# Minus the row maximum seeded into the score banks by ScalarE, with exp and row sums per head pair

### What does this kernel compute?

```python
# S = 2048 tokens, H = 16 heads, q and k of 128 + 64 numbers a head
scores = jnp.einsum('bhqd,bhkd->bhqk', qs, ks_) * scale
causal = jnp.tril(jnp.ones((s, s), dtype=bool))
scores = jnp.where(causal, scores, jnp.finfo(scores.dtype).min)
attn = jax.nn.softmax(scores, axis=-1)
out = jnp.einsum('bhqk,bhkd->bhqd', attn, v)
```

### Which lines change?

ScalarE copies minus the maximum, widened to all partitions, into the score banks ahead of the scores, for both heads of a pair with one instruction (`seed`). The three score products then add to what stands in the bank (`start=False`); the fourth matmul, `Dm`, the transposes of the maxima and VectorE's `shift` are gone. Minus the maximum is widened by a matmul whose stationary operand is the row maximum (bfloat16) broadcast over 128 columns, against minus the identity (`spread`), and VectorE copies it to SBUF (`widen`), now for every pair and head. The maximum is rounded to bfloat16, as `Dm` was before. Exp and the sums of GpSimd take both heads in one instruction of up to 1024 columns; the score ring is two bank pairs (four banks as before) and the ring of exp results four pairs (as much memory as before). The last two P*V steps of a pair are done within the first two key tiles of the next pair, and the copy of the finished pair (`values_out`) comes after that pair's second exp. Four zero matmuls at the start of each stage (`prime`) open the score banks.

```diff
-ST_RING, MX_RING, P_RING = 4, 2, 8
+ST_RING, MX_RING, P_RING = 2, 2, 4
...
         def spread_slots(qc):
-            return (units(qc) + 3, units(qc) + 5) if qc >= SHIFT_FROM else ()
+            return units(qc) // 2 + 3, units(qc) + 2
...
             def add_up(qc, p, half):
-                KT = TC * (qc + 1)
-                n0 = first_unit(qc) + p * units(qc)
+                KT = tiles_of(qc)
+                n0 = first_kt(qc) + p * KT
+                acc = Pacc[:, half]
                 pool.wait_ge(l_done, qc * NP + p + 1)
                 for kt in range(1, KT):
                     c0 = max(kt - TC * qc, 0) * P
-                    for s in range(2):
-                        n, i = n0 + 2 * kt + s, 2 * kt + s
-                        pool.wait_ge(exp_done, CR_EXP + n + 1)
-                        acc = Pacc[:, half, s, :]
-                        if kt == 1:
-                            ins = nc.gpsimd.tensor_tensor(acc[:, c0:], Pr[:, s, c0:], Pr[:, i, c0:], ALU.add)
-                            if c0:
-                                ins = nc.gpsimd.tensor_copy(acc[:, 0:c0], Pr[:, s, 0:c0])
-                            ins.then_inc(sum_done, 1 + 2 * s)
-                        else:
-                            pool.wait_ge(sum_done, CR_SUM + n - 1)
-                            nc.gpsimd.tensor_tensor(acc[:, c0:], acc[:, c0:], Pr[:, i % P_RING, c0:],
-                                                    ALU.add).then_inc(sum_done, 1)
+                    pool.wait_ge(exp_done, CR_EXP + n0 + kt + 1)
+                    if kt == 1:
+                        ins = nc.gpsimd.tensor_tensor(acc[:, :, c0:], Pr[:, 0, :, c0:], Pr[:, 1, :, c0:], ALU.add)
+                        if c0:
+                            ins = nc.gpsimd.tensor_copy(acc[:, :, 0:c0], Pr[:, 0, :, 0:c0])
+                        ins.then_inc(sum_done, 2)
+                    else:
+                        pool.wait_ge(sum_done, CR_SUM + n0 + kt)
+                        nc.gpsimd.tensor_tensor(acc[:, :, c0:], acc[:, :, c0:], Pr[:, kt % P_RING, :, c0:],
+                                                ALU.add).then_inc(sum_done, 1)
...
-            def scores_to_probs(qc, p):
-                KT = TC * (qc + 1)
-                n0 = first_unit(qc) + p * units(qc)
-                cuts = (KT, KT + 6)
-                for i in range(2 * KT):
-                    n = n0 + i
-                    c0 = max(i // 2 - TC * qc, 0) * P
-                    if i % 2 == 0 or qc < SHIFT_FROM:
-                        act.wait_ge(st_ready, n + 1)
-                    else:
-                        act.wait_ge(shifted, shifts(qc, p) + i // 2 + 1)
+            def seed(qc, p, kt, odd):
+                if kt >= tiles_of(qc):
+                    p, kt, odd = p + 1, kt - tiles_of(qc), 1 - odd
+                if kt == 0:
+                    act.wait_ge(wide_done, 2 * (qc * NP + p) + 2)
+                c0, bk = max(kt - TC * qc, 0) * P, 2 * (kt % ST_RING)
+                act.wait_ge(exp_done, CR_EXP - ST_RING + first_kt(qc) + p * tiles_of(qc) + kt + 1)
+                copy(ps[:, bk:bk + 2, c0:], minus_m[:, odd, :, c0:]).then_inc(seeded, 1)
+            def values_out(qc, p):
+                act.wait_ge(pv_done, CR_PV + first_kt(qc) + (p + 1) * tiles_of(qc))
+                copy(OT[:, bass.ds(p * CQ, CQ)], ps[:, BK_O, :]).then_inc(o_free, 1)
+            def scores_to_probs(qc, p, odd, ahead=True, behind=True):
+                KT = tiles_of(qc)
+                n0 = first_kt(qc) + p * KT
+                cuts = (KT // 2, KT - 5)
+                for kt in range(KT):
+                    n = n0 + kt
+                    c0 = max(kt - TC * qc, 0) * P
+                    act.wait_ge(st_ready, n + 1)
                     act.wait_ge(pv_done, n + 1)
                     act.wait_ge(sum_done, n + 1)
-                    nc.scalar.activation(Pr[:, i % P_RING, c0:], ps[:, i % ST_RING, c0:], ACT.Exp,
-                                         scale=SM_SCALE).then_inc(exp_done, 1)
-                    if qc == NC - 1 and i in cuts:
-                        cut_expert(p, cuts.index(i))
-                act.wait_ge(pv_done, CR_PV + n0 + 2 * KT)
-                copy(OT[:, bass.ds(p * CQ, CQ)], ps[:, BK_O, :]).then_inc(o_free, 1)
+                    nc.scalar.activation(Pr[:, kt % P_RING, :, c0:], ps[:, 2 * (kt % ST_RING):2 * (kt % ST_RING) + 2, c0:],
+                                         ACT.Exp, scale=SM_SCALE).then_inc(exp_done, 1)
+                    if ahead or kt < KT - ST_RING:
+                        seed(qc, p, kt + ST_RING, odd)
+                    if kt == LAG - 1 and behind:
+                        values_out(qc, p - 1)
+                    if qc == NC - 1 and kt in cuts:
+                        cut_expert(p, cuts.index(kt))
...
-                with act.Fori(0, NP) as p:
-                    scores_to_probs(qc, p)
+                act.wait_ge(primed, qc + 1)
+                for kt in range(ST_RING):
+                    seed(qc, 0, kt, 0)
+                scores_to_probs(qc, 0, 0, behind=False)
+                with act.Fori(0, NP // 2 - 1) as i:
+                    scores_to_probs(qc, 2 * i + 1, 1)
+                    scores_to_probs(qc, 2 * i + 2, 0)
+                scores_to_probs(qc, NP - 1, 1, ahead=False)
+                values_out(qc, NP - 1)
...
-            def subtrahend(qc, p, s):
-                k = (qc * NP + p) * 2 + s
-                dve.wait_ge(mt_ready, k + 1)
-                rows = ps[0:TC, BK_M, s * P:(s + 1) * P].unsqueeze(1).broadcast_to([TC, TC, P])
-                V.tensor_tensor(Dm[0:TC, p % 2, s, :].rearrange("p (j q) -> p j q", j=TC), rows, negblk,
-                                ALU.mult).then_inc(d_ready, 1)
...
-            def widen(qc, p, h):
-                dve.wait_ge(wide_ready, spreads(qc, p) + h + 1)
-                V.tensor_copy(minus_m[:, p % 2, h * CQ // 2:(h + 1) * CQ // 2],
-                              ps[:, BK_M, CQ // 2:]).then_inc(wide_done, 1)
-            def shift(qc, p, kt):
-                c0 = max(kt - TC * qc, 0) * P
-                i = 2 * kt + 1
-                if kt == 0:
-                    dve.wait_ge(wide_done, spreads(qc, p + 1))
-                dve.wait_ge(st_ready, first_unit(qc) + p * units(qc) + i + 1)
-                V.tensor_tensor(ps[:, i % ST_RING, c0:], ps[:, i % ST_RING, c0:], minus_m[:, p % 2, c0:],
-                                ALU.add).then_inc(shifted, 1)
+            def widen(qc, p, s):
+                dve.wait_ge(wide_ready, 2 * (qc * NP + p) + s + 1)
+                V.tensor_copy(minus_m[:, p % 2, s, :], ps[:, BK_M, :]).then_inc(wide_done, 1)
             def pair(qc, p, ahead=True, sums=None):
-                KT, U = TC * (qc + 1), units(qc)
-                slot = 0
-                def between():
-                    nonlocal slot
-                    if ahead:
-                        if slot < U:
+                KT, U = tiles_of(qc), units(qc)
+                for kt in range(KT):
+                    for slot in range(3 * kt, 3 * kt + 3):
+                        if ahead and slot < U:
                             maxima(qc, p + 1, slot)
-                        if slot == U // 2 + 2:
-                            subtrahend(qc, p + 1, 0)
-                        if slot == U + 1:
-                            subtrahend(qc, p + 1, 1)
-                        if slot in spread_slots(qc):
+                        if ahead and slot in spread_slots(qc):
                             widen(qc, p + 1, spread_slots(qc).index(slot))
-                    if slot == U // 4 + 1 and sums is not None:
-                        part_sums(qc, sums)
-                    slot += 1
-                for kt in range(KT):
-                    between()
-                    if qc >= SHIFT_FROM:
-                        shift(qc, p, kt)
-                    between()
-                    between()
+                        if slot == U // 4 + 1 and sums is not None:
+                            part_sums(qc, sums)
                     if qc == NC - 1 and kt in (KT - 6, KT - 3):
                         cut_expert(p, int(kt == KT - 3))
...
+                def prime():
+                    for b in range(2 * ST_RING):
+                        ins = T.matmul(ps[:, b, :], zerob, c16[:, 0:CQ], start=True, stop=True)
+                    ins.then_inc(primed, 1)
                 def max_unit(p, j):
                     s, i4, kc = j // (U // 2), j % (U // 2) // (qc + 1), j % (qc + 1)
                     w = CQ if kc < qc else P * (i4 + 1)
-                    b = 4 + j % MX_RING
+                    b = BK_X + j % MX_RING
...
-                def turn_max(p, s):
-                    k = (qc * NP + p) * 2 + s
+                def spread(p, s):
+                    k = 2 * (qc * NP + p) + s
                     pe.wait_ge(m_ready, k + 1)
-                    if qc or s or not isinstance(p, int) or p:
-                        pe.wait_ge(d_ready, k)
```

(164 more changed lines are left out.)

13 lines of the change are left out of this document (4 added, 9 removed).

### What did one profiled run look like?

How to read it: one execution, slowest core, us unless ns; L and a number is a source line. 1 busy time by engine, 2 the same in 40 slices (tenths; PEclk the granted TensorE clock), 3 DMA queues, 4 the chain that set the end, 5 groups by cost and what they waited for, 6 DMA issues and landing times.

```text
span 1484.4 us, 26542 instructions
## 1 busy us (share of the span) xinstructions
PE 1299.4 (88%) x7260; PEld 634.1 (43%) x7261; DVE 935.3 (63%) x2026; ACT 644.3 (43%) x1321; POOL 851.6 (57%) x900
## 2 busy tenths in 40 slices
PE   3989988899999789999999979999999999868830
PEld 2544564344446423333334632333333333647620
DVE  5555557654534777777663687767777683565536
ACT  3553535244443514444444432444444445347632
POOL 0073426566662747777777364778777778225535
PEclk9999999799999969999999977999999999979975
DMA  8000000000000000000000000000000000046754
GB/s 276 1 1 0 0 15 29 1 0 0 0 0 15 29 1 1 0 0 0 0 0 15 29 22 11 22 21 11 11 21 21 21 11 11 15 112 189 194 143 131
DMA packets 42931, 51.26 MB, mean 35 GB/s; under 512 B 5824, under 2 KB 39744, under 8 KB 42432
## 3 DMA queue, kind: packets, MB, share of 16 engines
q1 hardware_dynamic: 36816, 37.37, 8.1%
q0 software_dynamic: 4864, 10.51, 3.2%
q10 hardware_dynamic: 1200, 2.75, 0.6%
HBM read 35.78 MB, written 14.83 MB: 34 GB/s over the span
## 4 chain that ended last, share of the span: by engine, by line
PE 69%; DVE 13%; issue 6%; POOL 5%; DMA 3%; ACT 3%; DVEq 0%; POOLq 0%; SPq 0%; ACTq 0%
PE ps L1386 17%; PE ps L1202 10%; PE ps L1333 9%; PE ps L1203 9%; PE ps L1204 9%; PE ps L1362 5%; DVE mxp L834 4%; PE ps L1478 2%; DMA B<-xn_rows,tok_i 2%; POOL C L404 1%; DMA B<-in_L_attn_x 1%; POOL A L411 1%; PE ps L1462 1%; POOL C L408 1%; PE ps L1364 1%
## 5 line engine op out<-in xcount | busy, mean ns | idle before, releaser
L395 POOL TENSOR_TENSOR D<-D,B 128x512 f32<-128x512 f32 (+3 forms) x512 | 551.6, 1094 | 118.4 <-ACT B L525 112.7
L525 ACT ACTIVATE B<-ps 128x512 f32<-128x512 f32 (+3 forms) x640 | 335.0, 533 | 530.5 <-DVE ps L854 209.5
L834 DVE TENSOR_REDUCE mxp<-ps 128x1 f32<-128x512 f32 (+3 forms) x640 | 378.5, 605 | 190.6 <-PE ps L1333 130.0
L1386 PE MATMUL ps<-B,kv 128*64 128x512 f32 (+3 forms) x1280 | 290.1, 549 | 0.0
L1333 PE MATMUL ps<-KTh,A 128*128 128x512 f16 (+3 forms) x640 | 233.5, 378 | 27.9 <-DVE mxp L834 18.5
L1202 PE MATMUL ps<-A,KTh 128*128 (+3 forms) x640 | 225.8, 353 | 2.7 <-issue 2.3
L1203 PE MATMUL ps<-A,KTh 128*128 (+3 forms) x640 | 224.6, 351 | 0.0
L1204 PE MATMUL ps<-A,KTl 128*128 (+3 forms) x640 | 223.9, 350 | 0.0
L854 DVE TENSOR_TENSOR ps<-ps,D 128x512 f32<-128x512 f32 x224 | 143.2, 639 | 92.2 <-PE ps L1364 54.9
L388 POOL TENSOR_TENSOR D<-B 128x512 f32<-128x512 f32 (+1 forms) x64 | 76.3, 1199 | 195.8 <-ACT B L525 195.8
L1333 PEld LDWEIGHTS ps<-KTh,A 128*128 (+1 forms) x640 | 62.9, 99 | 227.7 <-issue 118.6
(11 more groups left out here) (209 smaller groups left out, 1793.3 us busy)
## 6 DMA issues: line engine op xcount, KB each, us to landing
results<-B SPq DMA_DIRECT2D x64, 128.0 KB
B<-in_L_attn_x SPq DMA_DIRECT2D x8, 512.0 KB, 4.0
xnTl<-in_L_ffn_experts_gate_up SPq DMA_DIRECT2D x16, 256.0 KB, 2.8
A<-in_L_attn_wq SPq DMA_DIRECT2D x1, 3072.0 KB, 26.0
D<-in_L_attn_wo SPq DMA_DIRECT2D x1, 2048.0 KB, 31.0
xn_rows<-B SPq DMA_DIRECT2D x4, 512.0 KB, 3.0
x_rows<-B SPq DMA_DIRECT2D x4, 512.0 KB, 4.1
xnTl<-in_L_ffn_experts_down SPq DMA_DIRECT2D x16, 128.0 KB, 2.5
```

The source lines that it names most:

```text
L395: nc.gpsimd.tensor_tensor(acc[:, c0:], acc[:, c0:], Pr[:, i % P_RING, c0:], ALU.add).then_inc(sum_done, 1)
L525: nc.scalar.activation(Pr[:, i % P_RING, c0:], ps[:, i % ST_RING, c0:], ACT.Exp, scale=SM_SCALE).then_inc(exp_done, 1)
L834: V.tensor_reduce(mxp[:, s, i4, kc:kc + 1], ps[:, 4 + j % MX_RING, 0:w], AX.X, ALU.max).then_inc(mx_free, 1)
L1386: T.matmul(ps[LORA * s:LORA * (s + 1), BK_O, c0:], kv[:, kt, 0:LORA], Pr[:, i % P_RING, c0:], start=(kt == 0), stop=(kt == KT - 1)).then_i ...
```

### How fast was the old version?

| | before |
|---|---|
| time, median of 3 runs | 1482.45 us (1481.38 to 1483.08) |
| span of the profiled execution | 1484.4 us |
| TensorE (PE) busy | 1299.4 us, 88% |
| VectorE (DVE) busy | 935.3 us, 63% |
| ScalarE (ACT) busy | 644.3 us, 43% |
| GpSimd (POOL) busy | 851.6 us, 57% |
| chain that ended last, by engine | PE 69%, DVE 13%, issue 6%, POOL 5%, DMA 3%, ACT 3% |

### Faster or slower?

Faster: a run takes 3.0% less time than it did.

The changed kernel took 1438.55 us (median of 4 runs, 1437.48 to 1441.16), the kernel before 1482.53 us beside it (4 runs). The ratio is 0.9703, with a 95% interval of 0.9689 to 0.9717: faster by 44 us. The span of the profiled execution fell by 48.7 us, from 1484.4 to 1435.7 us. That is more than the 44 us, because the kernel before was profiled in an execution whose span alone (1484.4 us) is longer than any of its timed runs (1483.08 us at most), while the changed kernel was profiled in its fastest one (1437.48 us).

What follows compares the result with a forecast made beforehand. TensorE was taken to set the time in the attention stages. Terms for matmul, shifts, added work, pair waits, first stage and stage starts: 75 + 8 - 10 - 15 - 13 - 4 = 41 us saved, thus 1441 us, range 1412 to 1470.

Steps and rivals of the forecast that it cites:

- The step that TensorE bounds the attention stages and that the matmul's time comes off: Attention stages: TensorE sets the time, and dropping the fourth score matmul's 176,128 columns saves 75 us.
- The step that VectorE, freed of its 143 us of shifts, would keep TensorE waiting less: Maxima scores: of the 18.5 us they wait for VectorE, perhaps 8 us go once its shifts are gone.
- The added work of TensorE: TensorE: 128-column matmuls per head and pair plus sixteen priming matmuls, 64 x 0.27 + 3.5 us, less 11 us: net 10 us.
- The step that exp, seed and the pair's copy stand in a row before the next pair's first P*V: Pair boundaries: new waits of 0.6 us a pair for 24 pairs, costing 15 us.
- The step that in the first stage the last spread, its copy and a seed lie open: First stage: this 2.4 us row is covered by only 0.8 us; 1.6 us for 8 pairs, costing 13 us.
- The last term: Stage starts: each is 1 us longer, costing 4 us in the sum.
- The ScalarE step: ScalarE: 1.04 us per 1024-element seed; exp plus seed 2.2 us per key tile, under TensorE's 3.0 or just under 2.3 us.
- The strongest way to slower: Two bank pairs: ScalarE or the scores-exp-seed loop binds, 3.0 us a key tile, about 1500 us; slower overall given 0.09.

### Why was the prediction right, and where its terms were off?

The prediction was 1441 us (1412 to 1470), and the changed kernel took 1438.55 us. The attention runs in four stages with 4, 8, 12 and 16 key tiles, each with eight pairs of heads. The main cause of the gain is that the fourth matmul of every score block is gone from TensorE, which is the engine that sets the time. With a matmul of zeros of the same width put back in its place, and nothing else changed, the kernel took 1506.53 us in place of 1438.55: that matmul is worth 68 us, more than the whole gain of 44 us. The rest of the change costs 24 us net. Exp and row sums in one instruction for both heads were not taken apart from that rest; no run shows what they do by themselves.

The step that TensorE bounds the attention stages and that the matmul's time comes off was right, but at 75 us it was sized somewhat too large: 68 us were measured. In the first stage, where TensorE waits for maxima and for seeds anyway, a pair gave 0.70 us in place of 1.07; in the three others 2.75, 2.10 and 2.96 us of the 2.77, 2.24 and 3.09 us that the columns make at full rate.

The step that VectorE, freed of its 143 us of shifts, would keep TensorE waiting less was right, but at 8 us it was sized too small. With the shifts taken out of the kernel before and the fourth matmul in their place, that kernel took 1503.01 us in place of 1484.18 us; a pair of the third stage took 1.21 us less and one of the fourth 1.12 us less than with the added matmul work on top: 18.6 us of waits in all. The 8 us had been taken from a list of waits (18.5 us of maxima scores behind VectorE), which counts idle time after the modelled ends of matmuls. Of these 18.5 us only 3.6 stood within the pairs of the third and fourth stage, where the shifts were, and those went; 5.6 us stood within the pairs of the first stage, where it is 7.0 us now. Starts show more than the list: 0.75 us from the fourth matmul to the next where 0.22 us would do, and the list put only 0.36 us of it down as idle.

The added work of TensorE, predicted at a net 10 us, came out at 10.4. The spreads now take 0.63, 0.44, 0.45 and 0.64 us a pair in the four stages, 17.3 us in all as was estimated for them, against 0.23, 0.31, 0.54 and 0.55 us for the transposes and spreads before, 13.0 us where 11 were estimated: 4.2 us more over 32 pairs. The sixteen priming matmuls took not the 3.5 us that were estimated at full clock but 1.7, 1.7, 1.2 and 1.7 us by stage (from the first of them to the next kind of work), 6.2 us. So the spreads that went saved 2 us more than was estimated, and the priming cost 2.7 us more. The priming matmuls of the fourth stage in the kernel after:

```profile
854.00 1.89 PE L1308 MATMUL ps<-c 128*128 128x512 bf16 x4 [1.42 <-DVE A L828]
```

and the window of 2 us that holds them (busy us and count of PE, PEld, DVE, ACT, POOL; then PEclk, the DMA share and GB/s):

```profile
854.00:856.00 2.00, 2.00 (x5) 0.73 (x6) 0.00 (x0) 0.00 (x0) 1.56 (x2) 0.50 0.02 1
```

TensorE had been idle for 1.42 us just before, and the granted clock of the window is 0.50, the lower level of 1.2 GHz; it had already been 0.50 in the 2 us ahead of it. The Trainium skill, on the page TensorE: Matmul & The Clock Gate, under Wait — 56ns, not 53.3ns?, gives 426.7 ns from start to start for 512 columns on a cold array and 215.7 ns on a warm one. By that, an estimate for four is 1.7 us cold; the trace agrees, with 1.68 us from the first priming matmul to the first maxima scores.

The step that exp, seed and the pair's copy stand in a row before the next pair's first P*V was right as a mechanism, but too large at 0.6 us a pair, 15 us. With the last two P*V steps put back into their own pair the pairs of the second, third and fourth stage took 0.12, 0.17 and 0.50 us less, 6.3 us in all, and the kernel took 1436.61 us. The wait for the copy is only 0.17 us a pair in the third and fourth stage, as other work of TensorE stands in front of that P*V step. The moved steps cost more by themselves, which the prediction had not counted: the three narrow P*V steps standing apart take 1.75 us where the same three in one run take 1.45 us, and two more matmuls a pair stand ahead of a P*V step, where 0.31 us pass in place of 0.22. Part of that comes back, since without P*V at the start of a pair the maxima scores wait for VectorE (in the third stage they start 0.39 and 0.35 us after the matmul ahead in place of 0.22 us). Moving P*V into the next pair, one part of the change, brought no gain that these runs show.

The step that in the first stage the last spread, its copy and a seed lie open was right, and nearly in size: the trace has 1.35 us of idle TensorE ahead of each pair's first scores (1.6 predicted). A pair there grew by 1.14 us, though the matmul gave 0.70 and spreads took only 0.40 more, so 1.44 us a pair or 11.5 us are due to the rest (13 predicted). With the two spreads moved to earlier slots in that stage alone the pair fell from 11.87 to 11.07 us and the kernel to 1433.72 us. So the late spread is the cause of 0.8 us of these 1.44; had the smaller ring of score banks set the pair, it would not have moved. The rest, with 0.84 us of idle TensorE, stays: there the second spread waits for VectorE to finish the row maximum, and no run shortened that.

The last term, 4 us for longer starts of the stages, is right in sign: what lies outside the four stages of scores grew by 7.7 us, and 6.2 us of that is the priming, which has its own term above, so 1.5 us stand against the 4. The first and last pairs of the stages, which run otherwise than those between, took 3.8 us more than the pairs between them tell. At the stages' ends, the matmul that makes the softmax denominators waited 8.5 us for VectorE's partial sums in place of 6.3 us.

The ScalarE step held: a seed of 1024 elements takes 1.028 us (1.04 predicted). The Trainium skill, on the page ScalarE: Activation LUTs, under What ACT_TABLE_LOAD costs, has 186 ns + 0.833 ns for each element with immediate scale and bias; by that an estimate for 1024 is 1.04 us, and the trace agrees. The strongest way to slower, with ScalarE or the ring of two bank pairs as the limit at 1.45 us each, did not come: in the fourth stage one exp plus one seed are 2.05 us of a key tile's 2.7 us on average (43.15 us over 16), and after each stage's first scores no score matmul of the second to fourth stage has idle time for a seed ahead of it.

So the total is closer than its terms. As measured (matmul, shifts, added work, P*V, first stage): 68 + 18.6 - 10.4 - 6.3 - 11.5 = 58.4 us, and the time fell by 44. The 14.4 us that are left can be placed, though no experiment has their causes. Within the pairs, beyond these terms, 0.44 and 0.33 us a pair were lost in the second and third stage and 0.22 us gained in the fourth, 4.4 us in all; in the third stage it is the size of the waits for VectorE's maxima named above. The first and last pairs of the stages took 3.8 us, what lies outside the scores beyond the priming 1.5 us, and 4.7 us are no loss of the kernel: the profiled spans, from which the terms by pair are read, lie 48.7 us apart and the medians 44. The term sized too small (the shifts, by 10.6 us) and the one for P*V, too large by 8.7 us, made up for the matmul, 7 us less than predicted, and for what was left out. That the total came within 3 us is in part luck.

A kernel without the priming matmuls was not tried. The Trainium skill says, on the page PSUM — Partial Sum Buffer, under The four PSUM rules, that writes of VectorE and ScalarE neither set nor clear the bits that decide between adding and overwriting, and that a matmul without the clearing flag adds to what stands there where the bit is set. That is what the priming matmuls rely on; no run here leaves them out.

### What carries over to other kernels?

Where one engine's stream has no gaps, count its instructions and move work off it, even onto an engine that then needs 196 us more: here 75 us of columns taken from TensorE gave 68 us back. Then look at the shortest stage, where a new row of handovers (spread, copy, seed, scores) has the least work to hide behind, and place its first link as early as its data allow. Take waits from the pitch between starts and not from a list of idle times, and check by itself each part that was changed along with the main one: moving P*V cost a little by the pairs.

### What did the runs show of the hardware that was not expected?

- P*V in float32 (four records per step and pair of heads) costs more in short pieces that stand apart: 1.75 us for steps of 384, 256 and 128 columns between other matmuls, 1.45 us for the same three in one run. And in the kernel after, a float16 matmul of 512 columns starts 0.31 us ahead of a P*V step where it starts 0.22 us ahead of another float16 matmul.
- Four 512-column matmuls at a stage's start took 1.68 us in place of some 0.9 (four times 0.22 us): TensorE had just idled, and its granted clock was 0.50, the level of 1.2 GHz.
- Before the change ScalarE loaded the exp table anew in each of the 32 pairs, 41.1 us in all at 1.28 us each; after it, four times. No run takes them out alone, but TensorE's record has no idle time from the second pair to the seventh of the second stage before the change, with such a load in each.
